# A decoder kernel: GpSimd's order in the state-space loop, and latent attention regrouped by two key tiles

## The diff under test

In the state-space loop GpSimd adds for pair k first and then subtracts for pair k + 2, and `turn` has two buffers.

In latent attention the loops are unrolled. TensorE goes in groups of two key tiles: scores of both (each over two banks, one exponential of 896 columns), then the values of the group before in one run, and five row score pieces in two banks (5 and 6). A row score piece now has 128 queries and 128 rows of contraction (21 pieces, not 24), read from `qa` itself; a DMA on the SyncE queue makes the one copy of the queries that remains. Keys are turned once into 64 rows and doubled by ScalarE, in banks 5, 6 and 7. The adds on GpSimd go in groups of four key tiles (9 adds of 896 columns per batch where there were 8), the rope sum is made once, not twice. Denominators are summed straight to 64 rows each, without the spreading matmul; their reciprocal is taken in four quarters.

Of functions that are replaced as a whole, the old lines are left out.

```diff
-        qb1 = sb("qb1", [P, 2, LR], F16, where=p5)
+        khi = sb("khi", [P, 3, S], F16, where=p5)
+        klo = sb("klo", [DC + 1, 3, S], F16, where=p5)
         qb2 = sb("qb2", [DC + 1, 2, LR], F16, where=p5)
-        qb3 = sb("qb3", [P, 2, LR], F16, where=p5)
-        rmp = sb("rmp", [2 * T, 3 * LH // 2], where=p5)
-        rmx = sb("rmx", [2 * T, LH // 2], where=p5)
-        rmn = sb("rmn", [LH // 2, 2 * T], F16, where=p5)
-        pe3 = sb("pe3", [KP, 6, NT], where=p5)
-        psm = sb("psm", [KP, 2, 2, NT], where=p5)
+        rmp = sb("rmp", [P, 3, QB], where=p5)
+        rmx = sb("rmx", [P, QB], where=p5)
+        rmn = sb("rmn", [QB, P], F16, where=p5)
+        pe3 = sb("pe3", [KP, TILES, 2, NT], where=p5)
+        psm = sb("psm", [KP, 3, 2, NT], where=p5)
         cx = sb("cx", [P, NT], where=p5)
...
-            with sp.Fori(0, B // 2 - 1) as j:
-                for d in range(2):
-                    sp.wait_ge(c_rp, 2 * j + (1 + d))
-                    latent_context(2 * j + (2 + d), d)
-            sp.wait_ge(c_cn, B + 1)
+            for b in range(B):
+                if b + 2 < B:
+                    sp.wait_ge(c_rp, b + 1)
+                    latent_context(b + 2, b % 2)
+                if b == 0:
+                    sp.wait_ge(k_lo, 2 * LH + 1)
+                if b >= 2:
+                    sp.wait_ge(c_sm, KT * (b - 1))
+                sp.dma_start(qb2[0:DC, b % 2, :], qa[DC * (b % 2):DC * (b % 2) + DC, b, :, :].rearrange("p h t -> p (h t)")).then_inc(c_qb[b % 2], 16)
+                sp.wait_ge(c_mn, b + 1)
+                sp.dma_start(qb2[DC:DC + 1, b % 2, :].rearrange("o (k n) -> o k n", k=QB), rmn[:]).then_inc(c_row[b % 2], 16)
...
             def ssm_fraction(k):
                 g.wait_ge(m_tu, k + 1)
-                g.tensor_tensor(frac[:, k % 3, :], frac[:, k % 3, :], turn[:], ALU.subtract).then_inc(m_fr, 1)
+                g.tensor_tensor(frac[:, k % 3, :], frac[:, k % 3, :], turn[:, k % 2, :], ALU.subtract).then_inc(m_fr, 1)
...
             for k in range(NP2):
+                if k == 1 or k % CHUNK == 2 and k // CHUNK + 1 < NP2 // CHUNK:
+                    g.wait_ge(m_fr, k + 2)
+                    ssm_inputs(0 if k == 1 else k // CHUNK + 1)
+                ssm_rotate(k)
                 if k + 2 < NP2:
                     ssm_fraction(k + 2)
-                if k == 1 or k % CHUNK == 2 and k // CHUNK + 1 < NP2 // CHUNK:
-                    g.wait_ge(m_fr, k + 3)
-                    ssm_inputs(0 if k == 1 else k // CHUNK + 1)
-                ssm_rotate(k)
             g.wait_ge(s_xr, 10)
-            g.memset(pick[:], 0.0).then_inc(s_c5, 1)
-            for q in range(4):
-                g.wait_ge(s_c5, 1 + q)
-                g.memset(pick[32 * q:32 * q + 32, 64 * (q % 2):64 * (q % 2) + 64], 1.0 / 32).then_inc(s_c5, 1)
-            g.wait_ge(s_c5, 5)
...
+            g.wait_ge(s_c5, 1)
             g.memset(klo[DC:DC + 1, :, :], 1.0).then_inc(s_c5, 1)
...
+            g.wait_ge(s_c5, 2)
+            def rope_swapped(b):
+                if b == 0:
+                    g.wait_ge(s_w5, 48)
+                g.wait_ge(c_ld[b % 2], 16 * (b // 2 + 1))
+                kx = kvx[:, b % 2, :, :]
                 own.done(g.tensor_tensor(kvt[:, :, 0:DC // 2], kx[:, :, DC // 2:DC], rks[:, :, 0:DC // 2], ALU.mult))
...
+            def rope_straight(b):
+                own.done(g.tensor_tensor(kvp[:], kvx[:, b % 2, :, :], rkc[:], ALU.mult))
+            def rope_sum(b):
+                if b >= 3:
+                    g.wait_ge(c_pv, KT * (b - 2))
+                own.wait()
+                g.tensor_tensor(kvr[:, b % 3, :, :], kvp[:], kvt[:], ALU.add).then_inc(c_rp, 1)
+                g.wait_ge(c_rp, b + 1)
+            def add_probs(b, k, nth):
+                tile = [pe3[:, (4 * k + n) % TILES, :, :] for n in range(4)]
+                if nth == 1:
+                    if b >= 1:
+                        g.wait_ge(c_dn, 3 * (b - 1) + k + 1)
+                    g.wait_ge(c_ex, KT * b + 4 * k + 2)
+                    g.tensor_tensor(psm[:, k, :, :], tile[0], tile[1], ALU.add).then_inc(c_pa, 1)
+                else:
+                    g.wait_ge(c_pa, 9 * b + 3 * k + nth - 1)
+                    g.wait_ge(c_ex, KT * b + 4 * k + nth + 1)
+                    g.tensor_tensor(psm[:, k, :, :], psm[:, k, :, :], tile[nth], ALU.add).then_inc(c_pa, 1)
+            def latent_pool(b):
+                for nth in (1, 2, 3):
+                    add_probs(b, 0, nth)
+                if b + 2 < B:
+                    rope_swapped(b + 2)
+                    rope_straight(b + 2)
+                add_probs(b, 1, 1)
+                if b + 2 < B:
+                    rope_sum(b + 2)
+                for nth in (2, 3):
+                    add_probs(b, 1, nth)
+                for nth in (1, 2, 3):
+                    add_probs(b, 2, nth)
...
+            for h in range(LH):
                 for hf in range(2):
...
+                if h in (5, 8):
+                    rope_swapped(h // 8)
+                if h in (6, 9):
+                    rope_straight(h // 9)
+                if h in (7, 10):
+                    rope_sum(h // 10)
+            for b in range(B):
+                latent_pool(b)
+            g.wait_ge(c_cn, B)
             g.memset(one6[:], 1.0).then_inc(s_c6, 1)
...
+            def keys_t(b, c, k):
                 pe.wait_ge(c_rp, b + 1)
...
+                for j in range(4 * c, 4 * c + 4):
+                    mm = pe.transpose(PS[0:DC, k, (j % 4) * KP:(j % 4) * KP + KP], kvr[:, b % 3, j, :], ident[0:KP, 0:KP])
                 mm.then_inc(c_tm, 1)
...
+            for c in range(3):
+                keys_t(0, c, c)
             latent_absorb(LH - 1, 1)
...
+            for c in range(3):
+                keys_t(1, c, 3 + c)
+            def row_bank(b, n):
+                return (6 if b == 0 else 5) + n % 2
+            def row_scores(b, n):
+                k, j = n % QB, n // QB
                 if n == 0:
...
+                    pe.wait_ge(c_khi, 6 * b + 6)
+                    pe.wait_ge(k_lo, 2 * LH + 1)
+                    if b >= 1:
+                        pe.wait_ge(c_klo, 3 * b + 3)
+                if n >= 2:
+                    pe.wait_ge(c_mr, PIECES * b + n - 1)
+                pe.matmul(PS[:, row_bank(b, n), 0:S // 3], qa[:, b, :, :].rearrange("p h t -> p (h t)")[:, k * P:(k + 1) * P],
+                          khi[:, b % 3, j * (S // 3):(j + 1) * (S // 3)], start=True, stop=True).then_inc(c_mm, 1)
...
+                pe.transpose(PS[0:QB, row_bank(b, 1), 0:P], rmx[:], ident[:]).then_inc(c_mt, 1)
+            def scores(b, j):
+                if j == 0:
+                    pe.wait_ge(c_khi, 6 * b + 6)
+                    pe.wait_ge(c_klo, 3 * b + 3)
+                if b or j >= 2:
+                    pe.wait_ge(c_ex, KT * b + j - 1)
                 keys = slice(j * KP, (j + 1) * KP)
...
+                queries = qa[:, b, :, :].rearrange("p h t -> p (h t)")
+                for hf in range(2):
+                    pe.matmul(PS[0:KP, 2 * (j % 2) + hf, 0:NT], khi[:, b % 3, keys], queries[:, hf * NT:(hf + 1) * NT],
+                              start=True, stop=False)
                 if j == 0:
...
+                    pe.wait_ge(c_qb[b % 2], 16 * (b // 2 + 1))
+                    pe.wait_ge(c_row[b % 2], 16 * (b // 2 + 1))
                 for hf in range(2):
...
+                    mm = pe.matmul(PS[0:KP, 2 * (j % 2) + hf, 0:NT], klo[:, b % 3, keys], qb2[:, b % 2, hf * NT:(hf + 1) * NT],
+                                   start=False, stop=True)
+                mm.then_inc(c_sm, 1)
+            def values(b, g):
+                if g == 0 and b >= 1:
+                    pe.wait_ge(c_cx, b)
+                for j in (2 * g, 2 * g + 1):
+                    pe.wait_ge(c_ex, KT * b + j + 1)
+                    for hf in range(2):
+                        mm = pe.matmul(PS[DC * hf:DC * hf + DC, 4, 0:NT], kvr[:, b % 3, j, :], pe3[:, j % TILES, hf, :],
+                                       start=j == 0, stop=j == KT - 1)
+                    mm.then_inc(c_pv, 1)
...
+                pe.wait_ge(c_pa, 9 * b + 3 * k + 3)
+                if k == 0 and b >= 1:
+                    pe.wait_ge(c_cn, b)
+                    pe.wait_ge(c_klo, 3 * min(b + 3, B))
+                for hf in range(2):
+                    mm = pe.matmul(PS[DC * hf:DC * hf + DC, 7, 0:NT], ones[:], psm[:, k, hf, :], start=k == 0, stop=k == 2)
                 mm.then_inc(c_dn, 1)
...
+            def latent_batch(b):
+                rows, keys = b + 1 < B, b + 2 < B
+                for g in range(GROUPS):
+                    if rows and g < 4:
+                        row_scores(b + 1, PER * g)
+                        row_scores(b + 1, PER * g + 1)
+                    if rows and g == 4:
+                        row_scores(b + 1, PER * g)
+                    if keys and g == 5:
+                        pe.wait_ge(c_mn, b + 2)
```

(198 more changed lines are left out.)

138 lines of the change are left out of this document (5 added, 133 removed).

## The computation

```python
# state-space layer: rotation of B and C by a running phase, then the recurrence
def _rope(v, phi):
    v1, v2 = (v[..., 0::2], v[..., 1::2])
    c, s = (jnp.cos(phi), jnp.sin(phi))
    return jnp.stack([v1 * c - v2 * s, v1 * s + v2 * c], axis=-1).reshape(v.shape)
...
h = a_t[..., None, None] * h + u_t[..., None] * b_t[:, :, None, :]
y = jnp.einsum('bhpn,bhn->bhp', h, c_t)

# latent cross attention: kv_c is ctx_512 (16, 1500, 64), H = 16, D_C = 64
kv_r = _apply_rope(kv_c, sin_k[None], cos_k[None])
q_r = jnp.einsum('bshq,hqr->bhsr', q_big, W_qr)
k_r = jnp.einsum('bld,hdr->bhlr', kv_r, W_kr)
scores = jnp.einsum('bhsr,bhlr->bhsl', q_r, k_r)
attn = jax.nn.softmax(scores, axis=-1)
ctx_c = jnp.einsum('bhsl,bld->bhsd', attn, kv_r)
ctx_lat = jnp.einsum('bhsd,hkd->bhsk', ctx_c, w_kc_kv)
```

## Where the time went without the edit

| | us |
|---|---|
| measured, median of 3 runs (1452.47 to 1453.51) | 1453.51 |
| profiled execution, its own time | 1451.25 |
| span of its trace | 1449.5 |
| busy: PE / DVE / POOL / ACT | 1189.8 / 990.1 / 690.9 / 576.4 |
| in the stretch 1050 to 1150 us (latent attention), busy PE / DVE / POOL / ACT | 98.47 / 77.63 / 74.14 / 42.73 |
| granted TensorE clock in that stretch | 1.00 |
| one row maximum, L1682 | 0.671 |
| one batch's query copies on DVE, L1671, L1673, L1674, mean each | 1.169, 1.804, 0.746 |
| one GpSimd sum over 896 columns, L574 / L577 | 2.107 / 2.078 |
| one exponential over 448 columns, L1337 | 0.547 |
| reciprocal over 448 columns, L1703 | 2.958 |
| state-space loop on DVE, one pair: L1546, L1549, L1551, L1552 / scans L1561 (two) / L1570 | 1.142, 1.144, 1.141, 1.141 / 2 x 1.069 / 1.064 |
| state-space loop on POOL, one pair: L510, L516, L518 | 2.093, 2.083, 2.084 |
| copies of the inputs on POOL, L530, 8 in all | 1.034 |

### Profiler output for the unedited kernel

The page is one execution under the profiler, slowest core; times in us unless marked ns, Lnnn a source line. Parts: engine busy times, 40 slices in busy tenths (PEclk is TensorE's granted clock), DMA queues, the critical chain, the costliest instruction groups (busy, mean ns, idle before and its releaser), DMA issues.

```text
span 1449.5 us, 21739 instructions
## 1 busy us (share of the span) xinstructions
PE 1189.8 (82%) x7472; PEld 617.5 (43%) x7472; DVE 990.1 (68%) x1358; ACT 576.4 (40%) x969; POOL 690.9 (48%) x425
## 2 busy tenths in 40 slices
PE   6787879685566666657999989999999999999981
PEld 3576435332565656653444323333333333333340
DVE  4665464356888888874566667777777777788348
ACT  3222221146776667721222324444444444444310
POOL 1000000202877776712644517776777777776500
PEclk9786899998555555558999969999999999999985
DMA  7000000030443334302111100000000000000000
GB/s 242 1 1 1 0 1 1 0 76 13 128 103 102 103 102 115 93 0 68 51 51 51 36 11 11 12 11 11 11 11 11 17 15 11 11 0 0 1 12 25
DMA packets 33789, 55.06 MB, mean 38 GB/s; under 512 B 10266, under 2 KB 21306, under 8 KB 33732
## 3 DMA queue, kind: packets, MB, share of 16 engines
q1 hardware_dynamic: 33476, 54.26, 13.2%
q10 hardware_dynamic: 256, 0.03, 0.0%
HBM read 52.87 MB, written 1.38 MB: 37 GB/s over the span
## 4 chain that ended last, share of the span: by engine, by line
POOL 32%; issue 27%; PE 27%; DVE 10%; ACT 3%; DMA 1%; POOLq 1%; SPq 0%; ACTq 0%; DVEq 0%
POOL psm L574 7%; POOL psm L577 4%; POOL rb L516 4%; POOL rc L518 4%; PE PS L914 3%; PE PS L923 3%; PE PS L997 3%; POOL frac L510 2%; POOL kvr L564 2%; PE PS L1019 2%; PE PS L934 2%; PE PS L987 2%; POOL kvp L559 2%; POOL kvr L565 2%; DVE rt L1551 1%
## 5 line engine op out<-in xcount | busy, mean ns | idle before, releaser
L1337 ACT ACTIVATE pe<-PS 125x448 f32<-125x448 f32 x384 | 202.4, 547 | 267.7 <-PE PS L988 254.4
L1682 DVE TENSOR_REDUCE rmp<-PS 112x1 f32<-112x500 f32 x384 | 234.5, 671 | 56.6 <-PE PS L974 56.6
L574 POOL TENSOR_TENSOR psm<-pe 125x896 f32<-125x896 f32 x64 | 134.9, 2107 | 122.4 <-ACT pe L1337 121.9
L997 PE MATMUL PS<-pe,kvr 125*64 125x448 f32 x768 | 187.3, 567 | 3.2 <-ACT pe L1337 3.2
L577 POOL TENSOR_TENSOR psm<-psm,pe 125x896 f32<-125x896 f32 x64 | 133.0, 2078 | 41.8 <-ACT pe L1337 39.5
L987 PE MATMUL PS<-qb,khi 128*125 128x448 f16 x384 | 150.1, 391 | 2.2 <-DMA qb<-rmn 2.2
L853 PE MATMUL PS<-rc,rb 64*64 64x56 f32 x2048 | 63.1, 312 | 106.4 <-POOL rc L518 106.4
L988 PE MATMUL PS<-qb,klo 65*125 65x448 f16 x384 | 137.0, 357 | 0.0
L510 POOL TENSOR_TENSOR frac<-frac,turn 128x896 f32<-128x896 f32 x32 | 67.0, 2093 | 119.3 <-ACT turn L1223 119.3
L865 PE MATMUL PS<-uh,mt 128*128 128x32 f32 x512 | 115.6, 402 | 0.0
L974 PE MATMUL PS<-khi,qb 64*112 64x500 f16 x384 | 112.1, 430 | 3.6 <-DVE qb L1674 3.3
(11 more groups left out here) (294 smaller groups left out, 2134.6 us busy)
## 6 DMA issues: line engine op xcount, KB each, us to landing
frac<-time_scratch SPq DMA_DIRECT2D x64, 224.0 KB, 4.3
ab<-decay_scratch SPq DMA_DIRECT2D x64, 224.0 KB, 3.6
kvx<-in_ctx_dram SPq DMA_DIRECT2D x16, 375.0 KB
lwq<-in_Lwq_dram SPq DMA_DIRECT2D x16, 128.0 KB, 2.1
lwo<-in_Lwo_dram SPq DMA_DIRECT2D x16, 128.0 KB, 2.1
lwc<-in_Lwc_dram SPq DMA_DIRECT2D x16, 96.0 KB, 2.1
xT<-in_xT_dram SPq DMA_DIRECT2D x1, 1024.0 KB, 5.1
wg<-in_Wg_dram SPq DMA_DIRECT2D x1, 1024.0 KB, 9.2
```

The lines of the kernel that those rows point to most:

```text
L574: g.tensor_tensor(psm[:, k % 2, :, :], tiles[0], tiles[1], ALU.add).then_inc(c_pa, 1)
L997: mm = pe.matmul(PS[DC * hf:DC * hf + DC, 6, 0:NT], kvr[:, slot, j, DC:2 * DC], pe3[:, (2 * j + hf) % 6, :], start=j == 0, stop=j == KT - 1)
L1337: act.activation(pe3[:, n % 6, :], PS[0:KP, 3 + n % 3, 0:NT], ACT.Exp).then_inc(c_ex, 1)
L1682: v.tensor_reduce(rmp[:, n:n + 1], PS[0:2 * T, n % 3, 0:S // 3], AX, ALU.max).then_inc(c_mr, 1)
```

## Timing with the edit

Run time went down by 7.8%.

The kernel takes 1338.97 us (median of 4 runs, 1337.68 to 1340.68) where the kernel before takes 1452.99 us; the ratio is 0.9219, 95% interval 0.9203 to 0.9235.

The account below looks back on a forecast made before the run. The prediction took TensorE to set the end in latent attention, with VectorE waiting for GpSimd in the state-space loop. 1453.5 - 50 - 15 gave about 1388 us, taken as 1392 for unseen waits; range 1370 to 1420.

Parts of the forecast that it names:

- 50 us less in latent attention: Latent attention: a batch falls to 29.5 us, 3.3 us less for each of 16 batches, 50 us in all.
- 15 in the state-space loop: State-space loop: a pair falls from 8.5 us to about 8.0, 15 us less over 31 steps.
- 4 added for waits not seen: Whole kernel: the terms give about 1388 us; 1392 is taken, for waits that the forecast did not see.
- TensorE then needs 28.4 us a batch, and with about 1 us of waits 29.5: Latent attention: TensorE's groups, row pieces, keys and sums take 28.4 us a batch, 29.5 with about 1 us of waits.
- 3.3 us less for each of 16 batches: Latent attention: each batch falls from 32.8 to 29.5 us, 50 us in all, nothing of it off the path.
- VectorE's own work is 7.77 us a pair: State-space loop: VectorE's own work was put at 7.77 us of the 8.5 us a step takes.
- with the sums ahead of the subtraction that wait mostly goes: State-space loop: VectorE's 26.2 us wait for GpSimd's rb mostly goes; about 8.0 us a pair, 15 us less.
- the rope pieces between the query rotations cost what the pieces before them did: Query rotations: the rope pieces placed between them cost about what the pieces before them did.
- The way to the other side: Latent attention: hand-over waits make a batch 34 us, adding 19 us less 15 from the loop, about 1458; slower 0.03.

## Afterwards

### Why the prediction was wrong in size, though right in direction

The forecast was 1392 us, from 50 us less in latent attention and 15 in the state-space loop, with 4 added for waits not seen. The measured time is 1339: 72.5 us less in latent attention and 37.5 in the state-space loop. So each of the two terms was 22.5 us too small, which is the larger error by far in the loop, and the 4 us were not needed. The remaining 4 us of the miss lie between the medians, which differ by 114.0 us, and these two stretches of the traces, which differ by 110.0. In the loop the cause is GpSimd's order: put by itself into the kernel before, it gives 37.1 us.

**Main cause, latent attention.** With the regrouping a steady batch falls from 32.82 to 28.60 us, 4.22 less, and 16 batches with the ends of the stretch give the 72.5 us. In the kernel before two limits took turns: VectorE's maxima where row pieces stood, TensorE's short blocks elsewhere. The change takes off both. What runs show of it:
- VectorE's pace, 1.3 us a batch. With maxima over half of the columns the kernel before took 1427.7 us, not 1451.4, and a batch 1.3 us less. In the kernel after the same edit leaves the steady batch at 28.6 us. The change had removed this wait; it has three pieces fewer, no query copies on VectorE, and five pieces per group of two key tiles where there were eight.
- Longer runs of values on TensorE, 0.9 us a batch net. With the values put apart again the kernel after took 1357 us, not 1339, and a steady batch 0.88 us more. TensorE's own work grew by 1.5 us there, an estimated 0.25 per alternation, and a wait of 0.64 us for VectorE's product of context and reciprocal went away. The same grouping put into the kernel before made it slower, 1457.0 us against 1451.4, and VectorE stood idle for 1.28 us behind each run of values (0.53 without the grouping); with VectorE relieved as well grouping gained some 11 us. It pays only with the other limit relieved.
- The rest, 2.0 us of the 4.22, was not run by itself. With the values apart a key tile without row pieces takes 1.81 us, as much as in the kernel before, so the longer runs of scores give nothing there. Read from the traces: three row pieces fewer are some 0.6 us; the spreading matmul that is gone held TensorE 0.76 us; waits of TensorE for exponentials and for GpSimd's adds, some 0.45 us a batch before, are gone; against that the sums take 2.25 us, not 1.8. That makes an estimated 1.4 us; what gives the other 0.6 stays open.

GpSimd is a rival that no run tested alone. The profile leads the chain that ended last in the kernel before through it (its adds `psm` have 41% of the chain in 900 to 1200 us), but the halved maxima left its work as it was and took 1.3 us off each batch, so it did not hold the batch at 32.8.

**The step that failed in latent attention: "TensorE then needs 28.4 us a batch, and with about 1 us of waits 29.5".** That TensorE sets the end was right, and so was nearly every part of its sum; the total and the waits put on top were too large. (The parts as written add up to 28.2, not 28.4.) Measured in a steady batch:

| us a batch | forecast | measured |
|---|---|---|
| six groups of two key tiles | 19.8 | 19.9 (6 x 3.31) |
| 21 row pieces | 4.4 | 4.3 ((4.34 - 3.31) / 5 each) |
| sums | 2.5 | 2.25 |
| turned keys and maxima | 1.5 | 1.5 |
| waits | about 1 | 0.6 |
| in all | 29.5 | 28.6 |

The sums are the two longer steps from one run of values to the next, 5.84 and 5.09 us, less 4.34 each; the turns are what the two steps with key turns, 4.03 and 4.96 us, hold beside scores and values (3.31 each), one row piece and the wait.

Over 15 batches the 0.9 us is some 14 us of the miss. The groups are built so that little is waited for: the values of a group need exponentials of the group before, and a row piece needs a maximum that is a score block old. All that stood in the diff, and no row showed the 1 us. The only wait of TensorE's matmuls in the steady part is that for VectorE's product, 0.64 us a batch.

**The step "3.3 us less for each of 16 batches".** It left out both ends of the stretch. The first two of the 15 steps from one batch's maxima to the next fall by 9.2 and 4.9 us, 5.6 more than two steady ones. From the last query to the first batch's maxima, and behind the last batch's, the kernel after is 3.5 us shorter in all. That makes some 9 us, the other part of the miss.

**The step "VectorE's own work is 7.77 us a pair" in the state-space loop.** This is the step that failed in the state-space loop, and the worst of the terms. The forecast took a step from 8.5 us to 8.0, 15 us in all; it went to 7.29, 37.5 in all. I had added the durations of the instructions, 1.14 us each for the products. But VectorE's next instruction starts before the record of the last one ends. The timeline of the kernel before, in the state-space loop:

```profile
507.37 1.14 DVE L1546 SCALAR_TENSOR_TENSOR rt<-bcn,bias,PS 128x896 f32<-128x896 f32 x1
508.43 1.14 DVE L1549 SCALAR_TENSOR_TENSOR rt<-bcn,bias,PS 128x896 f32<-128x896 f32 x1
509.49 1.14 DVE L1551 SCALAR_TENSOR_TENSOR rt<-bcn,bias,PS 128x896 f32<-128x896 f32 x1
510.55 1.14 DVE L1552 SCALAR_TENSOR_TENSOR rt<-bcn,bias,PS 128x896 f32<-128x896 f32 x1
511.60 2.06 DVE L1561 TENSOR_TENSOR_SCAN dec<-ab,PS 128x448 f32<-128x448 f32 x2
513.58 1.06 DVE L1570 TENSOR_TENSOR mt<-PS,dec 128x896 f32<-128x896 f32 x1
```

They start 1.06 us apart; four of these, the scans' 1.98 and the last product's 0.98 are 7.2 us a pair, and the loop after the change runs at 7.29. So the loop had 1.2 us to give per pair, not 0.7, and it gave all of it, not two thirds. The waits said so too: in the kernel before VectorE stood 26.2 us for GpSimd's first sum and 12.6 us for its second, 38.8 in all against the 37.5 gained, and only the first of them was counted. The Trainium skill ("Perfetto Trace Analysis", "Optimizing Scalar/DVE Operations") says that the write-acknowledgement part of a profiled instruction overlaps with the next one; this trace agrees, 1.14 us in the record and 1.06 from start to start.

**The step "with the sums ahead of the subtraction that wait mostly goes".** Right, and the order alone does it: put into the kernel before with a single phase buffer, it took 1414.3 us against 1451.4, and the loop 225.9 us, as with two buffers. Before, GpSimd stood for ScalarE's rounded phase (14 times in the loop, 56.3 us in all, up to 4.3 us at a time) ahead of a subtraction that nobody needed yet, with the sums that VectorE waited for behind it.

**The step that the rope pieces between the query rotations cost what the pieces before them did.** Right: from the state-space loop's end to the last query's correction the traces have 211.8 and 210.8 us.

**The way to the other side.** Two row banks and the key copies on ScalarE between exponentials were to cost a batch 34 us and bring 1458. A batch takes 28.6. The key copies stood in a gap that TensorE filled with scores and values of its own. The granted clock was 1.00 in the steady part of the latent loop before and after.

### What to carry to other kernels

Take an engine's floor from start to start of its instructions in a stretch where it waits for nothing, not from the sum of their durations, and count every wait in the loop that the change lets go. Where two engines set the pace in turns, an edit that relieves one of them can be worth nothing or less by itself (5.5 us slower here) and 11 us beside the other, so look at what the second engine has to do while the first is in its longer block. When a run puts work back, look also for a wait that has gone: 1.5 us of TensorE's work showed as 0.9 us a batch here. On an in-order engine put the work that somebody waits for ahead of the work that has itself to wait.

### What the runs showed of the hardware that was not expected

VectorE's product of context and reciprocal, which reads two tiles in SBUF, takes from 0.62 to 2.5 us, by what GpSimd does. Tile cn of the kernel after, and one such product in its timeline:

```profile
L1717 DVE TENSOR_TENSOR cn<-cx,rden x16: 624/2200/2292, 865.4 to 1270.4; 128x448 f32<-128x448 f32 x16
```

```profile
1005.91 4.24 POOL L582 TENSOR_TENSOR psm<-psm,pe 125x896 f32<-125x896 f32 x2
...
1008.44 2.19 DVE L1717 TENSOR_TENSOR cn<-cx,rden 128x448 f32<-128x448 f32 x1
...
1010.11 2.46 POOL L578 TENSOR_TENSOR psm<-pe 125x896 f32<-125x896 f32 x1
...
1010.69 0.62 PE L945 MATMUL PS<-ident,kvr 125*64 125x125 f32 x4 [0.62 <-DVE cn L1717]
```

It starts at 1008.44 while GpSimd's two adds run until 1010.15, and ends at 1010.63, 0.48 us behind them; GpSimd's next add then takes 2.46 us, where 2.07 to 2.08 is its usual. TensorE's last key turn waits 0.62 us for it. The Trainium skill ("SBUF — State Buffer", "Who interferes with whom") says that a VectorE instruction with two SBUF inputs contends with a GpSimd instruction that reads SBUF, and that issue order decides which of them is blocked; both numbers here agree. In all 13 steady batches the product ends 0.47 to 0.49 us behind the GpSimd add that was running. With maxima over half of the columns VectorE starts it a quarter of a microsecond sooner against that add, and it takes 2.46 to 2.50 us and ends 0.48 us behind the add again. With the values put apart it starts later, takes some 0.9 us, and TensorE does not wait for it. At 1237.24 us in the kernel after it starts just ahead of an add (1237.27): it takes 0.62 us and the add 2.54. So the wait of 0.64 us a batch is set by where the product falls against GpSimd's adds, and making VectorE faster ahead of it does not remove it.
